# A routed expert stage in 20 tiles of two 64-row blocks instead of 23 tiles of 128 rows

## The diff under test

A tile is now two blocks of 64 rows, each block of one expert. Both blocks are multiplied in the same step: block 0's rows are the stationary operand in columns 0 to 63 of the array and block 1's in columns 64 to 127. Block 0 reads its expert's weights in place; block 1's are first copied to a fixed place (w1 by VectorE, w2 by ScalarE). The biases b1 and b2 are fetched per row by two more indirect DMAs for each tile; b1 is added by VectorE in the evacuation, so that a gelu is one instruction for 512 columns instead of four. The weight of a row is picked by comparing with the row's expert number.

```diff
-TILES = TOPK * T + E - 1
+BLOCK = 64
+LANES = P // BLOCK
+TILES = -(-((TOPK * TOK - E) // BLOCK + E) // LANES)      # 20
...
+w1_lane = xr[:]...    # [P, KC, FF]; w2_lane = x_sb[:]...   # [P, FC, D]
 # gpsimd
+def hidden_bias(j):
+    after(pool, h_ready, 2 * (j - 1))
+    pool.indirect_dma_start(b1_rows[:, j % 2, :], None, b1,
+                            bass.IndirectOffsetOnAxis(ap=slot_e_i[:, j:j + 1], axis=0), ...)
+def out_bias(j):
+    after(pool, y_sum, j - 1)
+    pool.indirect_dma_start(b2_rows[:, j % 2, :], None, b2, ...)
     for j in range(TILES):          # after the scatter of tile j
         gather(j + 4)
+        hidden_bias(j + 3)
+        out_bias(j + 2)
 # tensor
 def up(j):
     for half in range(2):
+        pe.wait_ge(w1_copied, 2 * j + half + 1)
         for k in range(KC):
-            pe.matmul(bank_s[half][:, :], xgT[:, k, :], w1_sb[:, at(e, 1), k, cols])
+            pe.matmul(bank_s[half][0:BLOCK, :], xgT[:, k, 0:BLOCK], w1_sb[:, at(e, 1), k, cols])
+            pe.matmul(bank_s[half][BLOCK:P, :], xgT[:, k, BLOCK:P], w1_lane[:, k, cols])
 def down(j):
-    for c in range(FC):
-        pe.matmul(bank_o[:, 0:D], gT[:, c, :], w2_sb[:, at(e, 1), c, :])
+    for half in range(2):
+        pe.wait_ge(gelu_done, 2 * j + half + 1)
+        pe.wait_ge(w2_copied, 2 * j + half + 1)
+        for c in range(4 * half, 4 * half + 4):
+            pe.matmul(bank_o[0:BLOCK, 0:D], gT[:, c, 0:BLOCK], w2_sb[:, at(e, 1), c, :])
+            pe.matmul(bank_o[BLOCK:P, 0:D], gT[:, c, BLOCK:P], w2_lane[:, c, :])
+        last.then_inc(down_done, 1)
 # vector
 def hidden(j, par, round_):
+    dve.wait_ge(b1_ready[par], 16 * (round_ + 1))
-        dve.tensor_copy(h_sb[:, g * 512:(g + 1) * 512], bank_s[g][:])
+        dve.tensor_tensor(h_sb[:, g * 512:(g + 1) * 512], bank_s[g][:], b1_rows[...], ALU.add)
+def lane_weights(j, g):
+    e = dve.value_load(tile_e[0:1, 1, at(j, 1)], min_val=0, max_val=E - 1)
+    after(dve, up_done, 2 * j + g - 1)
+    dve.tensor_copy(w1_lane[:, :, cols], w1_sb[:, at(e, 1), :, cols])          # 128 x 1024
     # loop: hidden(j+1), lane_weights(j+2, 0), lane_weights(j+2, 1), rows_transposed(j+2), weighted(j)
 # scalar
 def gelus(j):
-        for c in range(4):
-            act.activation(gT[:, 4 * g + c, :], bank_p[g][:, c * P:(c + 1) * P], ACT.Gelu, bias=b1_col[...])
+        act.activation(gT[:, 4 * g:4 * g + 4, :], bank_p[g][:], ACT.Gelu)
+def lane_weights(j):
+    e = act.value_load(tile_e[0:1, 1, at(j, 1)], min_val=0, max_val=E - 1)
+    for g in range(2):
+        after(act, down_done, 2 * j + g - 1)
+        copy(w2_lane[:, 4 * g:4 * g + 4, :], w2_sb[:, at(e, 1), 4 * g:4 * g + 4, :])   # 128 x 1024
     # loop: lane_weights(j), gelus(j)
```

More of the change, by code:

```diff
@@ L148, in program @@
         wraw = w2_sb[:, E - 1].rearrange("p (w k) d -> p w k d", k=KC)
[L149 to L153, removed]
+        bias_col = sb("bias_col", [P, 3 * KC])
+        bq_col = bias_col[:, 0:KC]
+        bk_col = bias_col[:, KC:2 * KC]
+        bv_col = bias_col[:, 2 * KC:3 * KC]
         bk_par = sb("bk_par", [P, KC, 2])
@@ L204, in program @@
         oT = sb("oT", [P, KC, P])
-        bias_rows = oT[0:E * FC + 3 * KC, 0, :]
+        bias_rows = oT[0:3 * KC, 0, :]
         z = sb("z", [P, 3, D])
@@ L228, in reuse @@
                 f"p ({' '.join(names)}) -> p {' '.join(names)}", **dict(zip(names, dims)))
-        b2_row = sb("b2_row", [P, E, D])
+        b1_rows = sb("b1_rows", [P, 2, FF])
+        b2_rows = ctx_sb
+        w1_lane = xr[:].rearrange("p t r -> p (t r)")[:, 0:KC * FF].rearrange("p (k f) -> p k f", k=KC)
+        w2_lane = x_sb[:].rearrange("p t d -> p (t d)").rearrange("p (c d) -> p c d", d=D)
         gp = reuse(T, E)
@@ L243, in program, with in_kb @@
         tile_no = sb("tile_no", [P, TILES], F16)
-        tile_cmp = reuse(TILES, E)
-        tile_f = reuse(TILES)
-        tile_e = sb("tile_e", [P, TILES], I32)
+        unfilled = reuse(TILES)
+        def in_kb(n, first):
+            return kb[:].rearrange("p k o s -> p (k o s)")[:, first * (E - 1):(first + n) * (E - 1)].rearrange(
+                "p (n e) -> p n e", e=E - 1)
+        block_row = sb("block_row", [P, LANES, TILES])
+        block_cmp = in_kb(LANES * TILES, 0).rearrange("p (b j) e -> p b j e", j=TILES)
+        block_f = reuse(LANES, TILES)
+        slot_no = sb("slot_no", [P, TILES])
+        slot_cmp = in_kb(TILES, LANES * TILES)
+        slot_e = reuse(TILES)
+        slot_e_i = sb("slot_e_i", [P, TILES], I32)
+        tile_e = sb("tile_e", [P, LANES, TILES], I32)
         xg = reuse(2, ROW)
@@ L258, in program @@
         source_i, target_i = sb("source_i", [P, TILES], I32), sb("target_i", [P, TILES], I32)
-        meta = sb("meta", [P, 2, E])
+        picked = reuse(2, E)
+        weight = reuse(2, 1)
         bank_tr, bank_k, bank_v = bank("bank_tr"), bank("bank_k"), bank("bank_v")
@@ L290, in program @@
             sem(n) for n in ("tile_tokens_ready", "places_ready", "inverse_done"))
-        b2_ready, base_stored, rows_stored = (sem(n) for n in ("b2_ready", "base_stored", "rows_stored"))
+        base_stored, rows_stored, slot_e_ready = (sem(n) for n in ("base_stored", "rows_stored", "slot_e_ready"))
+        b1_ready, b2_ready = [sem("b1_ready0"), sem("b1_ready1")], [sem("b2_ready0"), sem("b2_ready1")]
+        w1_copied, w2_copied = sem("w1_copied"), sem("w2_copied")
         xg_ready = [sem("xg_ready0"), sem("xg_ready1")]
-        e_tr_done, e_tr_copied, up_done, h_ready, gelu_done, down_done, y_ready, meta_ready, y_sum = (
+        e_tr_done, e_tr_copied, up_done, h_ready, gelu_done, down_done, y_ready, weight_ready, y_sum = (
             sem(n) for n in ("e_tr_done", "e_tr_copied", "up_done", "h_ready", "gelu_done",
-                             "down_done", "y_ready", "meta_ready", "y_sum"))
+                             "down_done", "y_ready", "weight_ready", "y_sum"))
         y_added = [sem("y_added0"), sem("y_added1")]
@@ L298, in program @@
         x_read, row_copied = sem("x_read"), sem("row_copied")
+        picked_ready = sem("picked_ready")
         block = stack.enter_context(nc.Block())
-        CONSTS, TABLES, HEADS_MADE = 17, 8, 8
+        CONSTS, TABLES, HEADS_MADE = 17, 9 + LANES, 8
         @block.sync
@@ L315, in _ @@
             load_ctx(0)
-            sp.dma_start(bias_rows[0:E * FC, :], b1.rearrange("e (c p) -> (e c) p", p=P)).then_inc(biases_ready, 16)
             for n, r in enumerate((xbq, xbk, xbv)):
-                sp.dma_start(bias_rows[E * FC + KC * n:E * FC + KC * n + KC, :],
+                sp.dma_start(bias_rows[KC * n:KC * n + KC, :],
                              r.rearrange("(k p) -> k p", p=P)).then_inc(biases_ready, 16)
@@ L330, in _ @@
                 load_ctx(t)
-            sp.dma_start(b2_row[:], b2.partition_broadcast(P)).then_inc(b2_ready, 16)
             sp.wait_ge(wclip_ready, 8)
@@ L342, in _ @@
             sp.wait_ge(base_stored, 16)
-            sp.wait_ge(y_added[0], 16 * (TILES - TILES // 2))
+            sp.wait_ge(y_added[0], 16 * (TILES // 2))
             sp.wait_ge(y_added[1], 16 * (TILES // 2))
@@ L420, in tables @@
                 table(pool.iota(beyond[:], pattern=[[0, 1]], base=TOK + 1, channel_multiplier=1,
+                                allow_small_or_imprecise_dtypes=True))
+                for b in range(LANES):
+                    table(pool.iota(block_row[:, b, :], pattern=[[P, TILES]], base=BLOCK * b, channel_multiplier=0,
+                                    allow_small_or_imprecise_dtypes=True))
+                table(pool.iota(slot_no[:], pattern=[[P, TILES]], base=0, channel_multiplier=1,
                                 allow_small_or_imprecise_dtypes=True))
@@ L517, in gather @@
                     pool.wait_ge(e_tr_done, j - 1)
-                    pool.wait_ge(meta_ready, j - 1)
+                    pool.wait_ge(weight_ready, j - 1)
                 pool.indirect_dma_start(xg[:, par, :], None, rows,
@@ L521, in gather @@
                                         compute_op=ALU.bypass).then_inc(xg_ready[par], 16)
+            def hidden_bias(j):
+                after(pool, h_ready, 2 * (j - 1))
+                pool.indirect_dma_start(b1_rows[:, j % 2, :], None, b1,
+                                        bass.IndirectOffsetOnAxis(ap=slot_e_i[:, j:j + 1], axis=0),
+                                        compute_op=ALU.bypass).then_inc(b1_ready[j % 2], 16)
+            def out_bias(j):
+                after(pool, y_sum, j - 1)
+                pool.indirect_dma_start(b2_rows[:, j % 2, :], None, b2,
+                                        bass.IndirectOffsetOnAxis(ap=slot_e_i[:, j:j + 1], axis=0),
+                                        compute_op=ALU.bypass).then_inc(b2_ready[j % 2], 16)
             pool.wait_ge(tile_eq_ready, 1)
@@ L530, in _ @@
             pool.wait_ge(rows_stored, 16)
-            for j in range(4):
-                gather(j)
+            gather(0)
+            pool.wait_ge(slot_e_ready, 1)
+            hidden_bias(0)
```

(136 more changed lines are left out.)

## What the kernel has to compute

```python
xn = layernorm(x) * gamma + beta
probs = softmax(xn @ gate_w)                      # 1024 x 8
w, idx = top_k(probs, 2); w = w / w.sum(-1)
cw = sum(w[..., None] * one_hot(idx, 8), axis=2)  # 1024 x 8, two weights per token
h = gelu(einsum('bld,edh->eblh', xn, w1) + b1)    # w1: 8 x 256 x 1024
out_e = einsum('eblh,ehd->ebld', h, w2) + b2      # w2: 8 x 1024 x 256
out = einsum('ble,ebld->bld', cw, out_e) + x
```

## Where the time went without the edit

| | |
|---|---|
| median of 3 runs | 394.55 us (394.02 to 395.75) |
| the profiled execution | 393.44 us, its span 391.7 us |
| TensorE matmul (PE) | 325.6 us busy, 83% of the span |
| TensorE weight load (PEld) | 233.9 us, 60% |
| VectorE (DVE) | 201.8 us, 52% |
| ScalarE (ACT) | 155.2 us, 40% |
| GpSimd (POOL) | 138.3 us, 35% |
| expert stage, 197 to 388 us | PE 184.9, PEld 128.2, DVE 61.2, ACT 51.2, POOL 57.1 us busy; granted clock 1.00 |
| DMA in the expert stage | 27 GB/s, 17% of the engines' time |
| chain of waits, share of the span | down 20%, up 20% |

### Its profile

One profiled execution on the slowest core, in us unless ns is written; L12 is line 12 of the kernel. 1 busy time (PEld: TensorE's weight loads), 2 busy tenths in 40 slices (PEclk: granted clock), 3 DMA queues, 4 the chain that ended last, 5 costly groups with the idle time before them and its releaser, 6 DMA issues.

```text
span 391.7 us, 8136 instructions
## 1 busy us (share of the span) xinstructions
PE 325.6 (83%) x2481; PEld 233.9 (60%) x2482; DVE 201.8 (52%) x502; ACT 155.2 (40%) x426; POOL 138.3 (35%) x188
## 2 busy tenths in 40 slices
PE   2889788988887865274389999999999999999982
PEld 2667566756664543163146776677766776677761
DVE  2588857769698887565723323332333323332320
ACT  2445766675758763035022223322232223222330
POOL 4045437355476732300222322432234222432131
PEclk9999999999999997555599999999999999999997
DMA  7926075493661200000610312111111211122100
GB/s 230 216 52 220 3 236 209 176 367 120 220 212 27 82 3 2 0 0 0 223 39 15 49 30 27 27 27 30 27 27 21 48 28 19 27 34 37 15 6 0
DMA packets 23062, 30.68 MB, mean 78 GB/s; under 512 B 2774, under 2 KB 20124, under 8 KB 22908
## 3 DMA queue, kind: packets, MB, share of 16 engines
q10 hardware_dynamic: 10544, 16.78, 12.6%
q0 software_dynamic: 4416, 5.22, 8.3%
q1 hardware_dynamic: 8076, 8.34, 7.5%
HBM read 26.09 MB, written 5.14 MB: 80 GB/s over the span
## 4 chain that ended last, share of the span: by engine, by line
PE 63%; DVE 19%; issue 5%; ACT 4%; SPq 3%; DMA 2%; POOL 2%; ACTq 1%; POOLq 0%; DVEq 0%
PE bank_o L906 20%; PE score_banks L886 20%; PE bank_p L551 6%; PE bank_tr L551 3%; PE bank_o L685 3%; DMA gate_sb<-in_L_ffn_gate_w 2%; PE bank_k L832 2%; PE score_banks L643 2%; DVE rmax L962 2%; DVE probs L969 2%; ACT ziT L1353 1%; DVE kb L955 1%; PE score_banks L867 1%; DVE amax L1067 1%; SPq L327 1%
## 5 line engine op out<-in xcount | busy, mean ns | idle before, releaser
L1536 ACT ACTIVATE pT<-bank_p,bias_col 128x128 f32<-128x128 f32 x184 | 49.9, 382 | 127.3 <-PE bank_p L551 127.3
L906 PE MATMUL bank_o<-w_sb,pT 128*128 x368 | 83.3, 380 | 1.1 <-ACT pT L1536 1.1
L886 PE MATMUL score_banks<-w_sb,wproj 128*128 x184 | 83.0, 594 | 1.0 <-DVE wproj L1305 0.7
L540 POOL DMA_INDIRECT out<-wproj,target_i x23 | 36.5, 1585 | 121.5 <-DVE meta L1312 99.7
L906 PEld LDWEIGHTS bank_o<-w_sb,pT 128*128 128x128 f32 x368 | 68.3, 191 | 10.0 <-issue 1.8
L1300 DVE COPY probs<-score_banks 128x512 f32<-128x512 f32 x46 | 31.8, 691 | 52.8 <-PE score_banks L886 52.8
L886 PEld LDWEIGHTS score_banks<-w_sb,wproj 128*128 128x128 f32 x184 | 33.2, 191 | 34.4 <-issue 34.4
L551 PE MATMUL bank_p<-ident,probs 128*128 128x128 f32 x312 | 45.3, 280 | 0.1
L1320 DVE TENSOR_TENSOR wproj<-bank_o,b_row 128x256 f32<-128x256 f32 x23 | 9.8, 424 | 67.8 <-PE bank_o L906 67.8
L551 PEld LDWEIGHTS bank_p<-ident,probs 128*128 128x128 f32 x312 | 35.4, 143 | 6.7 <-issue 3.9
L519 POOL DMA_INDIRECT wproj<-rows,source_i x23 | 22.9, 995 | 16.1 <-issue 10.4
(11 more groups left out here) (211 smaller groups left out, 444.8 us busy)
## 6 DMA issues: line engine op xcount, KB each, us to landing
w_sb<-in_L_ffn_w ACTq DMA_DIRECT2D x15, 1024.0 KB, 7.6
rows<-xr SPq DMA_DIRECT2D x1, 1056.0 KB, 5.5
ctx_sb<-in_ctx SPq DMA_DIRECT2D x16, 64.0 KB, 3.6
b_row<-in_L_ffn_b SPq DMA_DIRECT2D x1, 1024.0 KB, 5.2
w_sb<-in_L_ffn_w SPq DMA_DIRECT2D x1, 1024.0 KB, 12.7
out<-x_sb SPq DMA_DIRECT2D x1, 1024.0 KB, 7.6
x_sb<-in_x SPq DMA_DIRECT2D x1, 640.0 KB, 6.1
wproj<-rows,source_i POOLq DMA_INDIRECT x23, 2.9
```

The source lines that it names most:

```text
L540: pool.indirect_dma_start(out_rows, bass.IndirectOffsetOnAxis(ap=target_i[:, j:j + 1], axis=0), y_sb[:, par, :], None, bounds_check=TOK - ...
L886: last = pe.matmul(bank_s[half][:, :], xgT[:, k, :], w1_sb[:, at(e, 1), k, half * 512:(half + 1) * 512].rearrange("p e f -> p (e f)"), sta ...
L906: last = pe.matmul(bank_o[:, 0:D], gT[:, c, :], w2_sb[:, at(e, 1), c, :].rearrange("p e d -> p (e d)"), start=(c == 0), stop=(c == FC - 1))
L1536: last = act.activation(gT[:, 4 * g + c, :], bank_p[g][:, c * P:(c + 1) * P], ACT.Gelu, bias=b1_col[:, bass.ds(e * FC + (4 * g + c), 1)])
```

## A guess before measuring

The prediction took TensorE to bound the 23 expert tiles, at 7.99 us each. It summed 394.5 - 24.0 (three tiles) + 2 (start) + 2 (weight loads) to about 375 us, 369 to 389 in 8 cases of 10.

## Timing with the edit

The edit saved 1.4% of the run time.

| | before | changed |
|---|---|---|
| median, first measurement | 394.62 us (4 runs) | 388.93 us (387.86 to 389.89, 4 runs), ratio 0.9859 (0.9827 to 0.9891) |
| median, second measurement | 393.74 us (7 runs) | 386.17 us (384.93 to 387.75, 4 runs), ratio 0.9809 (0.9767 to 0.9851) |
| the profiled execution (first) | 393.44 us, span 391.7 us | 389.89 us, span 388.1 us |
| a tile in the loop | 7.99 us | 8.58 us |

The kernel is 1.4 to 1.9% faster: three tiles fewer, but each of the twenty takes 0.59 us longer. The page of the changed kernel: busy time of the engines, then some groups by line (count | busy us, mean ns | idle before, releaser).

What follows compares the result with a forecast made beforehand.

Steps and rivals of the forecast that it cites:

- Three tiles fewer are worth 24.0 us: Expert loop: twenty tiles instead of 23, each keeping its 7.99 us if the two 64-column halves run side by side: -24.0 us.
- the attention scores: Evidence for overlap: 16 instructions of 128 moving columns took 0.67 us, against 1.8 one after another, 0.9 with row strips only.
- Halves that don't overlap: Rival in the expert products: a tile takes 15.2 us, the kernel ends near 515 us; slower was given 0.13 in all.
- Copies, gelus and gathers stay off the path: Expert loop: VectorE copies about 2.4 us a tile, ScalarE about 1.0 us each, two gelus, two more gathers: none on the path.
- the 1.22 us set for it: Expert loop: each VectorE copy of 1,024 elements was put at 1,224 ns, about 2.4 us a tile for two.
- The start costs 2 us: Ahead of the first product: VectorE's first copies and the new table operations add about 2 us.
- Twice as many weight loads may cost 0.1 us a tile: Expert products: twice the weight loads, of half the columns, may cost 0.1 us a tile, +2 us in all.
- 375 us: Whole kernel: the forecast time, 369 to 389 in 8 cases of 10; faster by over 0.5% was given 0.84.

## Afterwards

### Why the sum came out 14 us too low

**Main cause.** The changed kernel runs three expert tiles fewer, worth 24.0 us, but each tile took 8.58 instead of 7.99 us, because TensorE changes four times a tile between work on the whole array (transposes) and products on its two halves, and each change cost 0.15 us. That gave back 10.8 us. With half-array products alone put into the kernel before (its lower 64 rows multiplied by expert 0's weights), its tile took the same 8.58 us and the kernel 406.1 us in one run; with the row transposes moved next to the other transposes, which leaves two changes a tile, the changed kernel's tile took 8.28 us and the kernel 382.7 us, while the same move in the kernel before did nothing (7.98 us a tile; 394.5 against 393.8 us for the kernel).

Where the span went, from the second profile of the changed kernel (span 383.2 us), in which the clock ahead of the experts was as before the change:

| stretch | before | changed | difference |
|---|---|---|---|
| start to the store of the routed rows | 186.77 | 186.99 | +0.2 |
| from there to the first up product | 11.45 | 12.49 | +1.0 |
| to VectorE's first evacuation of up products in the third tile | 15.41 | 17.04 | +1.6 (0.6 of changes, 1.0 of waiting for VectorE at the second tile) |
| to the hidden transposes of the last tile | 164.63 | 150.85 | -13.8 (-24.0 of three tiles, +10.2 of changes) |
| to the start of the last scatter | 7.79 | 7.41 | -0.4 |
| to the end of the span | 5.65 | 8.42 | +2.8 |
| sum | 391.7 | 383.2 | -8.5 |

Point by point:

- *Three tiles fewer are worth 24.0 us, as a tile keeps its time if the halves overlap, which the attention scores bear out.* Right on the overlap, and so on the 24.0 us; a tile didn't keep its time, for the reason told at the weight loads. The two products of a pair start 0.01 us apart, and the down products of a tile took 3.60 us as pairs, 0.15 of it at their border, against 3.46 on the whole array. The Trainium skill, TensorEngine Tiling (Array Packing), Key Properties, has different tiles load and multiply in parallel; the trace agrees, as both loads and both products of a pair start within 0.01 us. Halves that don't overlap, which would have made 515 us, were not seen.
- *Copies, gelus and gathers stay off the path.* Right for the loop, where the half-array products alone give the whole 8.58 us. A VectorE copy of 1,024 elements took 0.74 us, less than the 1.22 us set for it, a ScalarE one 1.06 us; 42 more gathers in the kernel before left its tile at 7.99 us. What they cost lies outside the loop (below).
- *The start costs 2 us, ahead of the first product.* Right in size, and half of it in place: 1.0 us came ahead of the first product and 1.0 us at the second tile, whose rows VectorE evacuates only behind the copies of w1, and those wait for the first tile's products.
- *Twice as many weight loads may cost 0.1 us a tile, +2 us.* This is the step that failed. The term for what the half-array form adds to a tile was put on the number of loads and mis-sized: it measured 0.59 us a tile, 10.8 us in all, and it goes with the borders between the two forms, not with the loads. Within a run of products twice the loads cost nothing (0.43 us for an up pair, as for a whole-array instruction). The sum had no term for a border, though each tile has four, and the weight load ahead of a product was taken as hidden there as everywhere else.
- *The end.* No term stood for it. The span ended 8.4 us behind the start of the last scatter instead of 5.6. Over all profiles this goes with the number of GpSimd's indirect DMAs: 5.6 to 5.7 us with 46 of them (three kernels), 8.4 with 80 (the changed kernel twice and two variants), 9.0 with 88 (the kernel before with 42 more gathers), 0.08 us for each. That added gathers cause it is shown by the last. The time is that of GpSimd's closing DRAIN, for which the other engines wait: 5.61, 8.40 and 9.05 us. Why it grows with their number is open.
- *375 us.* With the measured terms the sum is 394.5 - 24.0 + 10.8 + 2.0 + 2.8 - 0.4 + 0.2 = 385.9, against 386.17 in the second measurement. The terms are the differences of the table, so that they add up is no test of the causes; those rest on the runs. The first measurement gave 388.93, and the prediction had no term for the 3 us above that.
- *The clock.* No term stood for it either. In the profiled execution of the first measurement the routed rows were stored 4.9 us later than in the second profile of the same kernel, 3.6 us of it in a stretch from 48 to 58 us with a granted clock of 0.50, which the second profile doesn't have. The code before the change isn't free of such falls: of its 13 runs beside the variants one took 397.74 us at a mean clock of 0.918, where the others had 0.933 to 0.938. But low mean clocks came more often with the change: 0.924 or less in nine of 16 executions, all four of the first measurement among them, against three of 35 of the kernels without it. Why is open, and the chip may play a part, as none of the four executions of the second measurement had one.

### What to carry to other kernels

Packing two small products into the two halves of the array works at full rate, but count the borders to whole-array work in each turn of the loop, and put work of one form together: moving the row transposes next to the others here was worth 0.30 us a tile, and cost nothing in the kernel without half-array products. When a change saves whole tiles, multiply the tiles that are left by the new time of a tile: a term of 0.15 us that came four times a tile took back 10.8 of the 24.0 us. Look at the time ahead of the first tile and behind the last one apart from the loop. Compare the granted clock of several executions before a late start in one profile is put down to the code.

### What the runs showed of the hardware that wasn't expected

- A change between 128*128 and 128*64 operands cost 0.15 us in either direction, and the first weight load behind it didn't run ahead of its product (it started at 291.65 us together with its transpose; 0.43 us ahead of it in the kernel before).
- Each indirect DMA of GpSimd lengthened the end of the program by about 0.08 us, though all of them but the last ones had long landed: GpSimd's closing DRAIN took 5.61 us with 46 of them, 8.40 with 80 and 9.05 with 88.
- The granted clock fell to 0.50 behind 1 us without a product in one execution of the changed kernel, and in the variant of it with the loads at the start put back it stayed at 1.00 behind such a microsecond.
